# A residual DCT and neural-ODE kernel: the next image's half loaded in four parts, and some VectorE and TensorE operations at other places

## What was changed

The load of a half is split into four DMAs of four channels, each with a semaphore of its own (`xs_part`). Part b is issued once batch b of the half before has been added, so that parts 0 to 2 stand ahead of the store of `x1` and part 3 behind it; all of them stand behind `last_piece`. VectorE waits for each part ahead of that part's statistics, which are now taken four channels at a time. `half_add` of batch 0 moves into the state update of slot 1, ahead of its first wait for GpSimd's power. `normalise_first` moves from ahead of the state update of slot 0 to behind the second split of the next convolution, and `euler(0, 2)` behind the first split. The statistics matmul of `Z2`, slot 0, moves from round 10 to round 3 of phase 1, in all 48 steps.

```diff
@@ SyncE
-            def load_half(index, n):
-                sp.wait_ge(x1_done, NBATCH * n + 1)
-                sp.dma_start(xs[:], x_half[bass.ds(index, 1)].rearrange("a h c w -> (a h) c w")).then_inc(xs_in, 16)
+            def load_part(index, n, b):
+                sp.wait_ge(x1_done, NBATCH * (n - 1) + b + 2)
+                sp.dma_start(xs[:, 4 * b:4 * b + 4, :],
+                             x_half[bass.ds(index, 1), :, 4 * b:4 * b + 4].rearrange("a h c w -> (a h) c w")
+                             ).then_inc(xs_part[b], 16)
...
                     with sp.If(g > 0):
                         last_piece(g, g * HALVES + s)
+                    after = (g + 1) * HALVES + s + 1
+                    for b in range(NBATCH - 1):
+                        load_part(after % NHALF, after, b)
                     store_half((g + 1) * HALVES + s)
-                    load_half(((g + 1) * HALVES + s + 1) % NHALF, (g + 1) * HALVES + s + 1)
+                    load_part(after % NHALF, after, NBATCH - 1)
@@ VectorE, post_state
                 nc.vector.scalar_tensor_tensor(out=a(T2), in0=a(T1), scalar=v(MS), in1=a(CYZ),
                                                op0=ALU.mult, op1=ALU.subtract, reverse1=True).then_inc(cov_done, 1)
+                if early:
+                    early()
                 dve.wait_ge(pow_done, n + 1)
...
+            def half_batch(b, n):
+                dve.wait_ge(xs_part[b], 16 * (n - HALVES + 1))
+                half_stats(range(4 * b, 4 * b + 4))
@@ VectorE, step
                 pre_of(Z1, 0, 9)
                 if kind == MID:
-                    dve.wait_ge(xs_in, 16 * first_place(hn) + 16)
-                    half_stats(range(0, 4))
+                    half_batch(0, hn)
                 post_of(Z1, 0)
                 stats_of(0, 0)
                 split_for(1, 0)
                 if kind == MID:
-                    half_stats(range(4, 7))
+                    half_batch(1, hn)
                 split_for(1, 1)
                 stats_of(0, 1)
                 if kind == MID:
-                    half_stats(range(7, 10))
+                    half_batch(2, hn)
...
                 split_for(1, 3)
-                if kind == MID:
-                    half_stats(range(10, 13))
-                post_of(Z1, 1, meanwhile=(lambda: half_stats(range(13, CQ))) if kind == MID else None)
+                post_of(Z1, 1, meanwhile=(lambda: half_batch(3, hn)) if kind == MID else None)
...
                 split_for(2, 3)
-                if kind == MID:
-                    normalise_first(hn)
                 update(0, lambda: euler(0, 0))
                 euler(0, 1)
-                euler(0, 2)
...
                 split_for(3, 0)
+                euler(0, 2)
                 split_for(3, 1)
+                if kind == MID:
+                    normalise_first(hn)
                 products_of(2, 0)
...
-                update(1, (lambda: added(0)) if kind == MID else lambda: euler(1, 0))
-                if kind == MID:
-                    euler(1, 0)
+                update(1, lambda: euler(1, 0), (lambda: added(0)) if kind == MID else None)
@@ TensorE, step
-                between = {(1, 10): lambda: statistics_of(Z2, 0)}
+                between = {(1, 3): lambda: statistics_of(Z2, 0)}
```

More of the change, by code:

```diff
@@ L256, in build @@
         xsb_in = sem("xsb_in")
+        xs_part = [sem(f"xs_part{b}") for b in range(NBATCH)]
         s_m0 = sem("s_m0")
@@ L429, in _ @@
                 load_start(image, image)
-            load_half(HALVES % NHALF, HALVES)
+            for b in range(NBATCH):
+                load_part(HALVES % NHALF, HALVES, b)
             for slot in range(SLOTS):
@@ L493, in _ @@
                 sp.wait_ge(xa_in[slot], 128 * GROUPS)
-            sp.wait_ge(xs_in, 16 * (first_place(HALVES * GROUPS) + 1))
+            sp.wait_ge(xs_in, 16 * SLOTS)
+            for b in range(NBATCH):
+                sp.wait_ge(xs_part[b], 16 * (HALVES * (GROUPS - 1) + 1))
             sp.wait_ge(x1_out, 16 * first_place(HALVES * GROUPS) + 16)
@@ L1031, in post, with post_state @@
                                                op0=ALU.mult, op1=ALU.subtract, reverse1=True).then_inc(post_done, 1)
-            def post_state(slot, ev, n, covs, meanwhile):
+            def post_state(slot, ev, n, covs, meanwhile, early):
                 done, mine = NPOST * n, NCOV * covs
@@ L1279, in split_for, with update @@
                     split(slot, conv, k, conv_at(g, s, phase), by_act, by_dve)
-                def update(slot, meanwhile):
+                def update(slot, meanwhile, early=None):
                     if keeps:
@@ L1285, in update @@
                                    posts_before(g, s, kind) + POSTS[kind].index((Z2, slot)),
-                                   2 * (5 * g + s) + slot, meanwhile)
+                                   2 * (5 * g + s) + slot, meanwhile, early)
                         return
```

## The computation

```python
# x: (16, 32, 112, 112) float32; every "group" of the norms is one channel of one image
def _gn(v):                                   # instance normalisation
    return (v - mean_hw(v)) / sqrt(var_hw(v) + 1e-5)

def dct(x):                                   # 2-D DCT, D is 112 x 112
    return einsum('lw,bckw->bckl', D, einsum('kh,bchw->bckw', D, x))

def odefunc(t, y):
    h = relu(gn(y, gn1_w, gn1_b))
    h = conv3x3(concat([t, h]), conv1_w) + conv1_b
    h = relu(gn(h, gn2_w, gn2_b))
    h = conv3x3(concat([t, h]), conv2_w) + conv2_b
    return gn(h, gn3_w, gn3_b)

x1 = x + dct(_gn(x))
y = _gn(x1)
for i in range(6):                            # six Euler steps
    y = y + (1 / 6) * odefunc(i / 6, y)
out = x1 + y
```

## Baseline

| | before |
|---|---|
| median of three runs | 3626.96 us |
| the profiled execution, its own time | 3623.7 us |
| its span in the profile | 3621.9 us |
| TensorE matmul, busy | 3012.7 us (83%) |
| TensorE weight load, busy | 2531.6 us (70%) |
| VectorE busy | 2723.5 us (75%) |
| ScalarE busy | 2497.7 us (69%) |
| GpSimd busy | 1012.9 us (28%) |
| mean granted TensorE clock | 0.936 |

### Profiler output for the unedited kernel

How to read it: one execution, slowest core, us unless ns; L and a number is a source line. 1 busy time by engine, 2 the same in 40 slices (tenths; PEclk the granted TensorE clock), 3 DMA queues, 4 the chain that set the end, 5 groups by cost and what they waited for, 6 DMA issues and landing times.

```text
span 3621.9 us, 147894 instructions
## 1 busy us (share of the span) xinstructions
PE 3012.7 (83%) x61716; PEld 2531.6 (70%) x61716; DVE 2723.5 (75%) x6289; ACT 2497.7 (69%) x3867; POOL 1012.9 (28%) x1293
## 2 busy tenths in 40 slices
PE   3589888888888888888988888888888888889984
PEld 3477777767777677776777767677777676778873
DVE  6577777777777777776877678777886777768883
ACT  0376678666786667866787567866678666787774
POOL 4034411443124331333313333133421344111111
PEclk7799999999999999999999999999999999999997
DMA  4300033111331131322303213141132211330113
GB/s 85 81 21 21 20 56 92 47 47 56 56 93 47 56 79 24 92 63 75 65 3 101 82 47 65 23 116 47 47 65 57 82 47 47 65 91 30 56 47 108
DMA packets 368816, 217.55 MB, mean 60 GB/s; under 512 B 353152, under 2 KB 353520, under 8 KB 366064
## 3 DMA queue, kind: packets, MB, share of 16 engines
q1 hardware_dynamic: 368112, 207.63, 22.9%
HBM read 104.85 MB, written 77.07 MB: 50 GB/s over the span
## 4 chain that ended last, share of the span: by engine, by line
issue 40%; DVE 17%; ACT 14%; PE 12%; POOL 11%; DMA 3%; SPq 2%; POOLq 1%; DVEq 0%; ACTq 0%
PE cps L1456 8%; ACT z L697 5%; ACT z L667 4%; DVE y L1093 3%; POOL m L547 3%; DVE ha L1089 2%; SPq L439 2%; DVE hb L1089 2%; POOL small L504 2%; POOL ha L535 2%; DMA y<-xa 1%; PE dps L1564 1%; ACT unread_z L687 1%; DVE unread_yz L1101 1%; ACT y L760 1%
## 5 line engine op out<-in xcount | busy, mean ns | idle before, releaser
L1456 PE MATMUL cps<-ha,w 64*64 64x392 f16 (+1 forms) x27648 | 1382.2, 343 | 134.8 <-DVE ha L1089 104.3
L1456 PE MATMUL cps<-hb,w 64*64 64x392 f16 x27648 | 1308.4, 339 | 173.9 <-DVE hb L1089 148.5
L1456 PEld LDWEIGHTS cps<-hb,w 64*64 64x64 f16 x27648 | 1093.9, 109 | 296.9 <-issue 188.0
L1456 PEld LDWEIGHTS cps<-ha,w 64*64 64x64 f16 x27648 | 1063.9, 109 | 323.7 <-issue 160.6
L667 ACT ACTIVATE z<-cps,bias_now 128x784 f32<-128x784 f32 (+2 forms) x1056 | 762.4, 738 | 614.6 <-PE cps L1456 606.2
L504 POOL TENSOR_TENSOR small<-small,half 128x1 f32<-128x1 f32 x304 | 168.5, 554 | 1777.1 <-DVE small L1020 1393.7
L1119 DVE BATCH_NORM_STATS2 bnt<-z 128x6 f32<-128x392 f32 (+1 forms) x768 | 390.0, 551 | 132.3 <-ACT z L667 131.4
L1089 DVE TENSOR_TENSOR hb<-z,hb 128x784 f16<-128x784 f32 x384 | 375.2, 977 | 100.1 <-ACT z L697 92.0
L1089 DVE TENSOR_TENSOR ha<-z,ha 128x784 f16<-128x784 f32 x384 | 378.8, 987 | 87.3 <-ACT z L697 83.1
L560 POOL TENSOR_SCALAR xn<-xs,m 112x112 f32<-112x112 f32 x336 | 399.0, 1198 | 5.8 <-POOL xn L560 5.8
L697 ACT ACTIVATE z<-z,small 128x784 f32<-128x784 f32 x384 | 395.9, 1031 | 3.9 <-DVE small L1029 3.2
(11 more groups left out here) (162 smaller groups left out, 2666.4 us busy)
## 6 DMA issues: line engine op xcount, KB each, us to landing
xa<-x_dram SPq DMA_DIRECT2D x128, 196.0 KB, 5.0
y<-xa SPq DMA_DIRECT2D x16, 1568.0 KB, 7.6
y_dram<-y SPq DMA_DIRECT2D x128, 196.0 KB, 4.7
xs<-in_x_dram SPq DMA_DIRECT2D x31, 784.0 KB, 8.5
x_dram<-x1s SPq DMA_DIRECT2D x30, 784.0 KB, 5.3
fin<-y_dram SPq DMA_DIRECT2D x30, 784.0 KB, 8.0
fin<-x_dram SPq DMA_DIRECT2D x28, 784.0 KB, 8.5
out_dram<-fin SPq DMA_DIRECT2D x28, 784.0 KB, 3.3
```

What stands on the lines that cost most here:

```text
L1456: return pe.matmul(dst, w[hin * 64:(hin + 1) * 64, kx, a, wl, :], src[:, :, 0:NA], start=(what == "X" and n == 0), stop=(what == "Y" and n ...
```

## Expected

The prediction took a load as the bound where the change acts: 3627 us, less 167 us for the load waits and 5 us for the moved operations, gave 3455 us, range 3425 to 3493 us.

## Measured

Change in run time: -4.0%.

| | before | after |
|---|---|---|
| median | 3636.03 us (4 runs, 3626.53 to 3648.03) | 3491.55 us (4 runs, 3479.89 to 3500.07) |
| the profiled execution, its own time | 3623.7 us | 3496.76 us |
| its span in the profile | 3621.9 us | 3494.9 us |
| mean granted TensorE clock | 0.936 | 0.955 |
| GpSimd busy | 1012.9 us | 891.2 us |

The ratio of after to before is 0.9599, with a 95% interval of 0.955 to 0.9648: 4.0% faster. VectorE, ScalarE and the weight loads do the same work (VectorE busy 2723.5 and 2722.9 us).

The account below looks back on a forecast made before the run.

Parts of the forecast that it names:

- The price of one such wait: VectorE's wait for the next image's half: removing it gains 7.6 us a place, 167 us over 22 places.
- The slow restart of TensorE: After a 6.12 us gap, 45 matmuls take 4.05 us, about twice as long as elsewhere, costing some 2 us more.
- The feared queue behind the result's store: Quarter loads land no earlier, all stalls stay, early statistics matmul blocks TensorE 1 us in 48 steps: 3675 us; slower: 0.02.
- the term for the moved operations: Earlier state update and statistics matmul placed seven rounds earlier, gain and cost put together: 5 us gained.
- early state update: Moved normalisation lets the state update begin about 1 us earlier, gaining at most 31 us over 28 steps.
- early statistics matmul: Seven rounds earlier, it can hold TensorE's queue for VectorE's products and ScalarE's squares; no separate size except 1 us if blocking.

## Afterwards

### Why the prediction was right, and where it missed

The prediction was a gain of 172 us to 3455 us, with a range of 3425 to 3493 us. The kernel took 3491.55 us, faster and just inside the upper end; of its four runs (3479.89 to 3500.07 us) two lie above 3493 us, so that it fell inside is in part luck. The kernel before, measured again beside it, took 3636.03 us, 9 us more than the time the prediction started from, so the gain was 144 us.

**The main cause is the load of the next image's half, which came too late.** Before, it was issued only when the previous half was wholly added and stored, and VectorE then stood idle for some 9 us with other work behind the wait. With the load split and issued early, and nothing else changed, the kernel took 3478.78 us against 3639.13 us, 160 us less, which is the whole gain. With everything of the change except that, it took 3691.01 us, 52 us slower than the kernel before.

**The price of one such wait was nearly right.** The prediction took 7.6 us a place, between 8.4 us from VectorE's timeline and 6.1 to 8.1 us from TensorE's. With the load in parts and nothing else changed, the 21 steps became 7.0 us shorter each (76.32 to 69.35 us), 146 us in all; with the whole change 7.7 us, 161.2 us in all, of which some 0.7 us a step is therefore not the load's. It is less than the 8.9 us for which VectorE stood idle at one such place, because other waits stand behind it: in the changed kernel VectorE waits 1.35 us there for TensorE's statistics. The prediction counted 22 places, 167 us. One of the 22 waits belongs to the first load of the kernel, where nothing can be overlapped, and it is still there with 5.1 us.

**The slow restart of TensorE was rightly counted.** At one such place before, TensorE stood idle for 6.12 us and then ran 45 matmuls in 4.05 us, 90 ns each, against 47 to 48 ns at full clock; the granted clock over these 4.05 us was 0.52, so nearly all of them ran at 1.2 GHz. With the gaps gone the mean granted clock rose from 0.936 to 0.955, and in the steps that had the wait from 0.93 to 0.99. The Trainium skill says the same of it, in "TensorE: Matmul & The Clock Gate", Part 1: an idle TensorE falls to half of its 2.4 GHz and has to be busy for a while to be let out. The trace agrees with that.

**The feared queue behind the result's store did no harm.** Where a result is stored (from the second group on), the three parts were issued behind it, in the second group from 1063.98 us, and the last of them had landed at 1069.16 us; VectorE came at 1071.74 us. A part landed in 4.4 us (median) after its issue.

**The step that failed is the term for the moved operations**, "I put both together at 5 us gained". The early state update and the early statistics matmul were to leave a small gain; only its upper bound of 31 us came from rows, the 5 us did not. They cost instead: 52 us in the kernel with the late load (3691.01 against 3639.13 us), and some 13 us beside the early load, which is not clear of noise. In the traces the steps with no load wait became longer by 40 us together. Against the load in parts alone, the whole change is 13 us slower by the medians (3491.55 and 3478.78 us, each with its own runs of before, the ratios' intervals of 0.955 to 0.9648 and 0.9543 to 0.9587 overlap) and 24.5 us by the profiled spans (3494.9 and 3470.4 us). What the moves do, as far as the runs tell it:

- The prediction never priced the Euler part behind the first split. By itself, on top of the early load, it cost 40 us (3518.30 and 3478.78 us). ScalarE reads that part to write `ha`, and its wait for it went from 7.1 to 44.1 us. TensorE's wait for `ha` grew by 24 us, and its matmuls took 30 us longer, at a mean granted clock of 0.940 against 0.950.
- The early statistics matmul was rightly feared in the steps that have more VectorE work between the products: the fifth step of a group became 1.7 us longer with that move alone (67.31 to 69.00 us), and in the changed kernel it was 2.2 us longer than with the matmul at its old place (70.10 and 67.94 us). TensorE's gap ahead of that matmul was 3.84 us there against 2.75 us, and the matmuls behind it ran at half clock for a while. But over the whole kernel it did not cost: alone it made no difference (ratio 0.9991 to 1.0022), as TensorE's wait for VectorE's `ha` fell by as much (104.3 to 79.9 us) as its wait at the matmul grew (49.8 to 75.6 us), and with it put back to its old place the changed kernel took 3505.88 us, 14 us more, though the intervals of the two ratios (0.9616 to 0.9668 and 0.955 to 0.9648) overlap.
- The gains and costs don't add up. Putting the Euler part back in the changed kernel, where the statistics matmul stands early, gave only 3 us (3488.18 us), although the same move had cost 40 us without the other ones. ScalarE's wait fell there as it should, from 45.9 to 6.6 us, but TensorE waits at the early statistics matmul whether the part is late or not (92.9 and 97.3 us, against 48.0 us with the load in parts alone). That this is why the move is worth so little there is argued from the waits and was not tested by itself. Neither the late normalisation nor the early half add was run alone, so which of them makes the steps s = 1 to 3 shorter (69.35 to 68.64 us) and s = 0 longer (71.71 to 73.01 us) is open.

### What to carry to other kernels

Where one buffer is refilled for the next round, issue the refill piece by piece, each as soon as its last reader is done, and wait for each piece only ahead of its first reader: 21 idle times of some 9 us went away here without a second buffer. The Trainium skill has the rule in "DMA: Bandwidth & Descriptors", Rules for kernel authors: issue early, compute, wait on the semaphore late; the kernel with the load in parts alone agrees with it, with 160 us. The Trainium skill's page "Perfetto Trace Analysis", Identifying Performance Opportunities, reads a gap that repeats as a possible lack of buffers; here the gap repeated 21 times, and issuing the load in parts and earlier was enough.

Before an operation is moved later on one engine, look up who reads its result: a part of `y` made some 1.5 us later on VectorE (behind a cast of 0.57 us and a subtraction of 0.98 us) gave ScalarE 37 us more of waiting and cost the kernel 40 us. Undo and add each part of a change by itself where it can be done, since one that costs 40 us in one surrounding was worth 3 us in another.

### What the runs showed that was not expected

- A quarter of the load (196 KB) lands in 4.4 us, the whole (784 KB) in 8.5 us (medians of the profiles' DMA issues): four times the bytes take about twice the time. Issued one behind the other, pieces overlap: three quarters had all landed 5.2 us after the first was issued (1063.98 to 1069.16 us). The whole load is slower in the steps than its size asks for: the two of 784 KB at the kernel's start took 6.0 us. In the steps it ran beside the store of `x1` and the load of `fin`, and the latter too went from 8.5 to 6.1 us once the load of `xs` came earlier.
- An idle gap of TensorE of 1.1 us more went with a step some 3 us longer. In all seven fifth steps of the changed kernel the gap was 3.84 to 3.94 us and the granted clock over the step 0.95; before, it was 2.75 us in all seven, and the clock 1.00 in five. The shorter gap is no safe one: with the load in parts and the Euler move, 38 matmuls behind a gap of 2.80 us took 3.21 us, 84 ns each, at a granted clock of 0.58.
- GpSimd was busy for 122 us less in the changed kernel (1012.9 to 891.2 us), with the same 1293 instructions. Its part of the normalisation alone took 136 us less (399.0 to 262.9 us). The moved VectorE operations did this: with the load in parts alone it was busy for 1016.3 us, with the late load and all the moves for 893.3 us. One and the same GpSimd instruction takes 0.43 to 2.76 us in the trace before; it took 0.43 us on average in the 28 cases where VectorE ran `BATCH_NORM_STATS2` all the while, and 1.93 us in the 28 where VectorE updated `y`. The kernel gained nothing by it: the one at 1016.3 us was no slower than the changed one.
